# ScalarE takes a unit's silu first in every conv step, and TensorE's token row transposes stand ahead of that step's up and gate products

## The edit

In ScalarE's program the silu of a unit becomes the first piece of each conv step that holds a unit. It stood behind the k and q evacuations and the query (steps 0 to 3), in step 3 also behind the first evacuation of the token transposes, and in step 4 behind the copy of the logits. In TensorE's program, in step 3, the first four token row transposes (`xn_transposes(t, 0)`) move ahead of the step's up product, and the second four (`xn_transposes(t, 1)`) ahead of the next unit's gate product, where they stood behind it. No instruction is added, removed or resized.

```diff
@@ ScalarE
             for g in range(1, G):
                 t = g - 1
                 for p in range(NP_):
+                    if (g, p) in UNIT_AT:
+                        silu(UNIT_AT[g, p])
                     if p < 4 and g + 1 < G:
                         k_evac(g + 1, p)
                         q_evac(g + 1, p)
                         if p < 3:
                             query(g + 1, p + 1)
                     if p == 2:
-                        if (g, p) in UNIT_AT:
-                            silu(UNIT_AT[g, p])
                         token_rows(t)
                     if p == 3:
                         xn_evac(t, 0)
-                    if (g, p) in UNIT_AT and p not in (2, 4):
-                        silu(UNIT_AT[g, p])
-                    if p == 3:
                         xn_evac(t, 1)
                         for c in range(2):
                             xn_high(t, c)
                     if p == 4:
                         lg_copy(t)
-                        if (g, p) in UNIT_AT:
-                            silu(UNIT_AT[g, p])
                         exps(t)
@@ TensorE
                     if p == 4:
                         logits(t)
+                    if p == 3:
+                        xn_transposes(t, 0)
                     if UNIT_AT.get((g, p)) == 0:
                         gate_of(0)
...
                     if p == 0:
                         out_tr(t, 0)
                     if p == 3:
-                        xn_transposes(t, 0)
+                        xn_transposes(t, 1)
                     if (g, p) in UNIT_AT and UNIT_AT[g, p] + 1 < LATE:
                         gate_of(UNIT_AT[g, p] + 1)
                     if p == 0:
                         out_tr(t, 1)
-                    if p == 3:
-                        xn_transposes(t, 1)
```

## The program it belongs to

```python
kv = jnp.einsum('bhil,bhjl->bijhl', k_, v_)
y = jnp.fft.irfft(jnp.fft.rfft(kv, n=2 * L) * jnp.fft.rfft(ssm_kernel, n=2 * L), n=2 * L)[..., :L]
out = y + kv * D[None, None, None, :, None]
out = jnp.einsum('bijhl,bhil->bjhl', out, q_)
...
x = (w_norm * (xf * jax.lax.rsqrt(var + EPS)))
probs = softmax(x @ w_router)
w_topk, sel = jax.lax.top_k(probs, K)
...
g = jnp.einsum('ech,ehf->ecf', buf, w_gate)
u = jnp.einsum('ech,ehf->ecf', buf, w_up)
y = jnp.einsum('ecf,efh->ech', silu(g) * u, w_down)
...
sh = silu(x @ sw_gate) * (x @ sw_up) @ sw_down
out = out + sigmoid(x @ w_shared_gate) * sh
...
x = x + jnp.tanh(g_xattn[0]) * xattn(ctx, ctx, layernorm(x))
x = x + jnp.tanh(g_ffn[0]) * ffn(layernorm(x))
```

## Baseline

| | |
|---|---|
| time, median of 3 runs | 306.62 us (306.55 to 307.03) |
| the profiled execution's own time | 306.88 us |
| its span in the trace | 305.1 us |
| mean granted TensorE clock | 0.987 of full speed |
| TensorE (PE) busy | 267.0 us, 88% |
| VectorE (DVE) busy | 206.3 us, 68% |
| GpSimd (POOL) busy | 192.3 us, 63% |
| ScalarE (ACT) busy | 123.0 us, 40% |
| chain that ended last | PE 50%, DVE 24%, DMA 11%, issue 6%, ACT 5%, POOL 1% |

### Its profile

How to read it: one execution, slowest core, us unless ns; L and a number is a source line. 1 busy time by engine, 2 the same in 40 slices (tenths; PEclk the granted TensorE clock), 3 DMA queues, 4 the chain that set the end, 5 groups by cost and what they waited for, 6 DMA issues and landing times.

```text
span 305.1 us, 5025 instructions
## 1 busy us (share of the span) xinstructions
PE 267.0 (88%) x1492; PEld 224.7 (74%) x1492; DVE 206.3 (68%) x588; ACT 123.0 (40%) x344; POOL 192.3 (63%) x265
## 2 busy tenths in 40 slices
PE   2977748999989989887769898899999999999891
PEld 2967638887888878776658687777777777777680
DVE  4599999899969989769835521144444444675495
ACT  2446726774669011475035810343333333321100
POOL 2897995938989686881677677026666666467100
PEclk9999997999999999997999999999999999999999
DMA  4996998999941120110199981529999997974898
GB/s 150 303 338 212 332 267 275 342 346 325 307 163 40 39 97 24 62 53 35 35 267 301 266 224 26 155 73 209 223 217 220 216 231 142 254 147 52 203 355 297
DMA packets 53402, 59.65 MB, mean 195 GB/s; under 512 B 6824, under 2 KB 49000, under 8 KB 53376
## 3 DMA queue, kind: packets, MB, share of 16 engines
q1 hardware_dynamic: 42368, 47.24, 51.4%
q0 software_dynamic: 7680, 8.95, 15.5%
q10 hardware_dynamic: 3328, 3.15, 3.0%
HBM read 36.83 MB, written 27.21 MB: 210 GB/s over the span
## 4 chain that ended last, share of the span: by engine, by line
PE 50%; DVE 24%; DMA 11%; issue 6%; ACT 5%; POOL 1%; SPq 1%; DVEq 0%; ACTq 0%; POOLq 0%
PE Y L1285 10%; PE pg L1111 7%; DMA expert_sum<-shared,ide 6%; DVE arena L817 5%; PE pu L1111 5%; PE Y L1303 3%; PE pd L1303 3%; PE pu L1148 3%; PE Y L1099 3%; DVE x_sb L1018 3%; PE Y L1101 3%; PE Y L1100 3%; PE pm L1191 2%; PE Y L1276 2%; DVE arena L802 2%
## 5 line engine op out<-in xcount | busy, mean ns | idle before, releaser
L408 POOL DMA_INDIRECT dispatched<-rows,dsu x64 | 63.3, 990 | 28.5 <-issue 19.0
L484 POOL DMA_INDIRECT expert_sum<-shared,ide x32 | 50.0, 1563 | 42.2 <-DVE shared L1008 33.5
L817 DVE TENSOR_REDUCE arena<-arena 128x128 f32<-128x1024 f32 x32 | 38.6, 1210 | 0.2
L1099 PE MATMUL Y<-arena 128*128 128x144 f32 x128 | 27.5, 297 | 12.9 <-DVE arena L809 12.5
L995 DVE TENSOR_TENSOR arena<-arena,Y 128x176 f32<-128x176 f32 x32 | 10.8, 338 | 35.1 <-ACT arena L715 35.1
L1099 PEld LDWEIGHTS Y<-arena 128*128 128x128 f32 x128 | 20.8, 194 | 16.0 <-issue 13.4
L708 ACT ACTIVATE arena<-Y,wn 128x128 f32<-128x128 f32 x64 | 20.0, 363 | 29.6 <-PE Y L1276 29.5
L565 ACT ACTIVATE silu<-pg 128x512 f32<-128x512 f32 x20 | 11.9, 596 | 45.2 <-PE pg L1111 45.1
L1101 PE MATMUL Y<-arena 128*128 128x144 f32 x128 | 26.9, 293 | 0.0
L827 DVE TENSOR_TENSOR act<-silu,pu 128x512 f32<-128x512 f32 x20 | 13.7, 684 | 19.5 <-PE pu L1111 14.1
L1100 PE MATMUL Y<-arena 128*128 128x144 f32 x128 | 26.6, 290 | 0.0
(11 more groups left out here) (191 smaller groups left out, 661.2 us busy)
## 6 DMA issues: line engine op xcount, KB each, us to landing
expert_sum<-zrow SPq DMA_DIRECT2D x3, 2176.0 KB, 14.1
arena<-expert_sum SPq DMA_DIRECT2D x24, 256.0 KB, 5.5
dispatched<-zrow SPq DMA_DIRECT2D x1, 4624.0 KB, 20.3
rows<-dispatched SPq DMA_DIRECT2D x32, 144.5 KB, 3.1
arena<-in_L_ffn_w_gate_dram SPq DMA_DIRECT2D x18, 176.0 KB
arena<-in_L_ffn_w_up_dram SPq DMA_DIRECT2D x18, 176.0 KB
arena<-in_L_ffn_w_down_dram SPq DMA_DIRECT2D x18, 176.0 KB
first_slots<-in_L_ffn_w_gate_dram SPq DMA_DIRECT2D x14, 176.0 KB
```

What stands on the lines that cost most here:

```text
L408: pool.indirect_dma_start(buf, bass.IndirectOffsetOnAxis(ap=dsu[:, t % 2, j:j + 1], axis=0), rows[:, t % 2, j // K, :], None, bounds_check ...
L484: pool.indirect_dma_start(accs[a], bass.IndirectOffsetOnAxis(ap=ide[:, e % NO:e % NO + 1], axis=0), ye(e), None, compute_op=ALU.add, bound ...
L817: dve.tensor_reduce(oT[:, g % 2, :, 2 * HD * p:2 * HD * (p + 1)].rearrange("l e (a j) -> l a e j", a=2), Z[:, p % 2].rearrange("l (a e) j ...
L1099: pe.matmul(yv[:, 0], TT[:, h, P:L], kvv[:, 0], start=True, stop=True)
```

## Expected

In the third and fourth rounds of conv steps, a chain of waits passing between TensorE, ScalarE and VectorE was taken to set the time. 306.6 - 0.9 (third) - 0.95 (fourth) = 304.8 us, range 303.1 to 306.4.

## Measured

Run time went down by 1.0%.

The changed kernel took 304.56 us (median of 7 runs, 303.7 to 305.03). The kernel before, on the same chips, took 307.9 us (median of 7, 306.55 to 310.64). The ratio is 0.9896, with a 95% interval of 0.986 to 0.9933: faster by 1.0%, or 3.2 us of 307.9. The two profiled executions took 306.88 and 304.13 us, and their spans are 305.1 and 302.4 us. Some executions run slow, at a lower granted clock (one of the 19 of the kernel before that the experiments are compared with, and six of the 13 of the kernel with only the third round's part, its profiled one among them), and the ratios are of the others.

The account below looks back on a forecast made before the run.

Parts of the forecast that it names:

- Third round, 0.9 us from two silu waits: Conv steps of group 2: gate products stop waiting 0.33 us twice; with restarts 0.9 us goes, and VectorE's top-k follows.
- Fourth round, 0.95 us: Conv steps of group 3: 1.45 us of silu wait and restart goes, 0.5 us for token rows comes; all passes on.
- The rest shifts as a whole: Work after the rounds (statistics, last tokens' slots, dispatch, experts) hangs on the rounds' end and should shift as a whole.
- VectorE's long small copy: Copy of 2.09 us at 90.71 shows outside delays over 1.5 us; meeting two more gives about 307.9 us; slower 0.10.

## Afterwards

### Why the prediction was right, and where it was not

The forecast was 304.8 us from 306.6, a gain of 1.85 us, and the kernel took 304.56. That the time was met so closely is in part luck. The kernel before itself took 307.9 us in the comparison, not 306.6; the gain was 3.2 us (2.1 to 4.3), and the forecast gain lies just below that interval. One of the two terms of the forecast was wrong, and a larger gain that was not forecast took its place.

**The main cause.** The gain is in the fourth round, the conv steps of the last group. Its silu of step 3 no longer stands behind the evacuation of the token transposes, so TensorE's next gate product does not wait for it (1.26 us before) and the router's logits come 1.05 us earlier. This lead lets the mask that VectorE makes from its top-k run before one of GpSimd's subtractions and not behind it: the mask takes 0.29 us instead of 1.91. With only the fourth round's part of the change the kernel took 304.5 us, ratio 0.989 to the kernel before, as the whole change has (0.9896). With no silu moved, but that subtraction put before the mask, the ratio was already 0.9913 (0.9876 to 0.995).

**Third round, 0.9 us from two silu waits: the wrong step.** The waits did go, and with them the 0.1 us by which the first product behind a wait was longer (0.50 us against 0.40 and 0.39). The top-k started 1.43 us earlier, more than forecast. The step that failed is the next one, that VectorE passes this on: it passed on nothing. VectorE's mask and its weighting of the rows by the exponentials each read two inputs from SBUF, and each was stretched until GpSimd's subtraction was over, to 2.11 and 2.25 us. The weighting ended at 98.13 us, against 98.20 before, and 0.07 us is what VectorE's rows of the two traces stood apart ahead of its first lead. GpSimd's instructions follow from its own queue and had moved by 0.07 us as well. With the third round's part of the change alone, the ratio was 0.9981 (0.9951 to 1.0011) and the weighting ended at 98.27.

**Fourth round, 0.95 us: right.** The wait of 1.26 us with its restart went, and a wait of TensorE for the token rows of 0.31 us came, as forecast. The top-k started 1.05 us earlier, 0.98 of it from this round. The forecast gave the moved transposes no gain of their own, and they have none: with the silu first and the transposes in their old places the top-k came another 0.60 us earlier, yet the small copy behind it was held by GpSimd for nearly as long, and the time was 304.35 us, not to be told from 304.56.

**The rest shifts as a whole: right for these two traces, not in general.** The last tokens' first update stood 2.77 us earlier, the experts' first transposes 2.72 (192.53 against 195.25), and the span is 2.7 us shorter. With only the fourth round's part changed, that update stood 2.95 us earlier and the experts' first transposes only 1.43 (193.82). There TensorE's granted clock was at 0.50 from about 156 to 159 us, while the last tokens' logits were made, and the way from their normalisation to their top-k took 8.56 us against 7.09. In the two traces compared such a stretch lay elsewhere and cost both about 0.45 us.

**VectorE's long small copy: the right sign, read only one way.** The forecast took a copy of 2.09 us for only 16 elements a partition as a risk, of meeting more such delays. It was one, in the third round. But the kernel before already paid for such a delay on its critical stretch (1.91 us at the mask), and the same shift can step out of one. The sum did not come out by its terms: 0 instead of 0.9 us in the third round, 0.98 in the fourth, and not forecast 0.11 at the small copy and 1.62 at the mask, together 2.7 us where 1.85 was forecast.

The Trainium skill, in SBUF — State Buffer, section "SBUF: two separate sides", says that GpSimd shares a pair of SBUF ports with VectorE, which a VectorE instruction with two SBUF inputs needs as well, against a GpSimd one that reads SBUF, and that whichever starts first has it for the whole instruction while the other stands. The trace agrees in that the mask and the weighting ended 0.15 to 0.16 us behind a GpSimd instruction. Two rows differ from what one would read there, and the measurement decides. The weighting, from 95.88, stood through three GpSimd instructions in a row. And in the kernel before the mask, recorded from 134.12, stood until the end of a subtraction that is recorded only from 134.58.

What stays open: the runs put the gain at 3.2 us (2.1 to 4.3), the two traces at 2.7. The profiled execution of the kernel before took 306.88 us, 1.0 less than the median, that of the changed kernel 304.13, 0.4 less, which is about the size of the difference. How the gain divides between the earlier logits and the short mask is read from the traces alone: the interval with only the subtraction moved (0.9876 to 0.995) and that of the whole change (0.986 to 0.9933) overlap.

### What to carry to other kernels

A wait that goes gains nothing lasting if a little later its engine meets another engine's fixed timetable, as in the third round here: look not only at who waits, but at instructions that take several times what their size asks (0.3 us of work in 2 us), and find what ends when they end. When two engines disturb each other in this way, moving the disturber can be the smaller change: putting one GpSimd subtraction two dispatch instructions earlier gave a ratio of 0.9913, with nothing else touched. And test each part of a change alone, even when the total agrees with the forecast.

### What the runs showed of the hardware

- A VectorE instruction that is held shows no idle time in the profile; the wait is inside its own duration. The mask of 128 x 128 elements took 0.29 us free and 1.91 to 2.12 us held, the weighting 0.35 us free and 1.26 to 2.27 us held, and the small copy 0.17 us free (for the last tokens, at 163.98 in the kernel before) and up to 2.13 us held.
- A VectorE instruction did not get in between GpSimd instructions that follow one another without a gap: the weighting stood from 95.88 to 98.13 while three of them ran, which ended at 96.16, 96.75 and 97.98.
- GpSimd's dispatch instruction (the indirect DMA) did not hold the mask: at 132.96 it took 0.29 us inside a dispatch of 132.26 to 133.25. It seems to hold the small copy, though no run was made for it: the copy took 0.43 us from 132.87 in the kernel before and 0.63 us from 89.28 in the changed kernel, and ended at 133.30 and 89.91, where a dispatch ended at 133.30 and 89.85. In the kernel before, a mask recorded from 134.12 stood until 136.03, although the subtraction is recorded only from 134.58, behind a dispatch; whether it was held already by what was queued behind that dispatch was not tried.
- What a stretch at TensorE's lower clock costs depends on where it falls. For some 3 us at a granted clock of 0.50 (1.2 GHz), the kernel before and the changed kernel lost about 0.45 us each, where VectorE's chain set the pace (140 to 143 and 147 to 149 us), and the kernel with only the fourth round's part lost 1.47 us on the way to the last tokens' top-k (156 to 159 us). Why it fell at these times is not shown.
